# A state-space layer and a mixture of experts: indices of tiles without a run-time check, and a combine with a buffer per unit

**Trace summary.** How to read it: one execution, slowest core, us unless ns; L and a number is a source line. 1 busy time by engine, 2 the same in 40 slices (tenths; PEclk the granted TensorE clock), 3 DMA queues, 4 the chain that set the end, 5 groups by cost and what they waited for, 6 DMA issues and landing times. The chain is left out here.

```text
span 820.4 us, 12590 instructions
## 1 busy us (share of the span) xinstructions
PE 614.9 (75%) x3055; PEld 294.4 (36%) x3071; DVE 672.7 (82%) x1349; ACT 428.9 (52%) x886; POOL 561.6 (68%) x538
## 2 busy tenths in 40 slices
PE   9777889889877887887886747774319988888900
PEld 4322223323222222222321212211318878878800
DVE  4298999999999999999989999997326777777754
ACT  3757685765666567468474543341105444444424
POOL 4355876868888898899797789777644554444533
PEclk9889999999999999999997887767559999999965
DMA  3195384685589576576557548640036556555555
GB/s 89 42 215 129 85 197 103 163 189 125 135 206 259 119 165 144 138 164 161 116 133 166 117 110 198 149 102 27 27 105 160 171 163 172 163 171 161 162 153 167
DMA packets 60390, 117.39 MB, mean 143 GB/s; under 512 B 8816, under 2 KB 37296, under 8 KB 52256
## 3 DMA queue, kind: packets, MB, share of 16 engines
q1 hardware_dynamic: 54560, 107.20, 54.2%
q0 software_dynamic: 4320, 8.99, 3.4%
q10 hardware_dynamic: 1440, 0.40, 0.2%
HBM read 100.21 MB, written 16.35 MB: 142 GB/s over the span
## 5 line engine op out<-in xcount | busy, mean ns | idle before, releaser
L550 POOL TENSOR_TENSOR hc<-hs,Crep 128x1024 f32<-128x1024 f32 x128 | 300.8, 2357 | 95.1 <-DVE hs L1379 75.0
L1379 DVE TENSOR_TENSOR_SCAN hs<-bank,state,flow 128x512 f32<-128x512 f32 x256 | 312.7, 1266 | 16.8 <-ACT bank L1122 10.6
L1122 ACT ACTIVATE bank<-bank,negA 128x512 f32<-128x512 f32 x256 | 164.1, 659 | 184.1 <-PE bank L795 183.1
L795 PE MATMUL bank<-delta,sel 64*128 64x512 f32 x512 | 159.0, 700 | 84.4 <-DVE hs L1379 84.1
L1362 DVE TENSOR_TENSOR flow<-flow,bank 128x2048 f32<-128x2048 f32 x63 | 142.7, 2265 | 0.0
L1263 ACT ACTIVATE flow<-bank,b1T 128x128 f32<-128x128 f32 x284 | 81.1, 368 | 83.1 <-PE bank L985 75.3
L795 PEld LDWEIGHTS bank<-delta,sel 64*128 64x128 f32 x512 | 42.5, 201 | 178.4 <-DVE hs L1379 145.8
L985 PE MATMUL bank<-flow 128*128 128x128 f32 x568 | 81.8, 288 | 15.6 <-issue 12.6
L670 POOL DMA_INDIRECT results<-flow,idn x71 | 69.8, 983 | 33.7 <-issue 33.7
L804 PE MATMUL bank<-hc,kc 128*32 128x512 f32 x512 | 74.7, 658 | 9.9 <-POOL hc L550 9.9
L985 PEld LDWEIGHTS bank<-flow 128*128 128x128 f32 x568 | 70.4, 195 | 28.5 <-issue 20.1
(11 more groups left out here) (193 smaller groups left out, 795.7 us busy)
## 6 DMA issues: line engine op xcount, KB each, us to landing
flow<-du_d SPq DMA_DIRECT2D x63, 1024.0 KB
flow<-L_ffn_W SPq DMA_DIRECT2D x71, 256.0 KB
xg<-xs SPq DMA_DIRECT2D x71, 66.0 KB
hs<-results SPq DMA_DIRECT2D x16, 256.0 KB, 4.4
du_d<-du SPq DMA_DIRECT2D x28, 128.0 KB
xin<-L_attn_x SPq DMA_DIRECT2D x8, 256.0 KB, 3.0
out<-hc SPq DMA_DIRECT2D x8, 256.0 KB, 2.6
results<-flow,idn POOLq DMA_INDIRECT x71
```

Source lines behind the costliest of these rows:

```text
L550: nc.gpsimd.tensor_tensor(hc[:, Q % 2, two, :], hs[:, Q % 2, two, :], Crep[u % 3][:].unsqueeze(1).broadcast_to([P, 2, T]), ALU.mult).then_ ...
L795: ins = nc.tensor.matmul(dbank[2 * odd + i][:], sel[rows, odd, q % 4, :], delta[u % 2][rows, q // 4, :])
L1122: nc.scalar.activation(dbank[G % 4][:], dbank[G % 4][:], ACT.Exp, scale=negA[:, ch:ch + 1]).then_inc(s_ex, 1)
L1379: nc.vector.tensor_tensor_scan(hs[:, Q % 2, j, :], dbank[G % 4][:], flow[Q % 3][:, j, :], state[:, Q // QUADS % 2, Q % QUADS, j:j + 1], AL ...
```

**Old kernel.**

| what | value |
|---|---|
| time, median of 3 runs (lowest to highest) | 822.85 us (821.9 to 824.73) |
| the profiled execution: time, span | 822.21 us, 820.4 us |
| expert loop, first hidden product to last scatter's issue | 613.3 to 784 us; first to last output's end 168.6 us over 71 tiles |
| 700 to 780 us: PE, DVE, ACT, POOL busy | 71.41, 57.72, 38.35, 39.35 of 80 us |
| 700 to 780 us: granted clock, DMA share, GB/s | 1.00, 0.58, 164 |
| closest two transposes of tiles (640 to 648 us) | 1.90 us, PE |
| copies of two tiles on DVE (640 to 643 us) | 2.18 us apart |
| SyncE's queue, 600 us on: longest waits | 14.0 us for ACT in the combine, 12.2 us for the last scatters; none over 1.8 us in the expert loop |
| combine, from the first load's issue to the end | 786.4 to 820.4 us |
| 796 to 806 us: DMA share, GB/s | 0.87, 241 |

**Task.**

```python
def ffn(x, Wg, bg, W1, b1, W2, b2):          # x: 4096 tokens of 128
    scores = softmax(x @ Wg + bg)            # 8 experts
    topk_probs, topk_idx = top_k(scores, 2)
    h = gelu(einsum('nd,edh->enh', x, W1) + b1[:, None, :])      # 512 wide
    eo = einsum('enh,ehd->end', h, W2) + b2[:, None, :]
    sel = take_along_axis(transpose(eo, (1, 0, 2)), topk_idx[:, :, None], axis=1)
    return einsum('nk,nkd->nd', topk_probs, sel)

x = layernorm(x + mamba(x, ...))             # (2, 2048, 128), a scan over 2048 steps
out = layernorm(x + ffn(x, ...))
```

**Modification.** Every index is loaded by one helper, which declares the same bounds and leaves out the check of them at run time. In the combine each of the eight units has a buffer of its own (two more stretches of SBUF are used), so all 16 loads are issued before the first store, and no load waits for a sum. A partition holds four consecutive tokens, in the loads and in the stores, where it held tokens 128 apart: 2,048 B in one piece where there were four of 512 B.

```diff
--- before.py
+++ after.py
@@ -78,6 +78,10 @@
 
         def sem(name):
             return ctx.enter_context(nc.semaphore(name))
+
+        def index(entry, engine, most):
+            return nc.values_load(entry, engines=(engine,), min_val=0, max_val=most,
+                                  skip_runtime_bounds_check_because="the tables are made on the chip within these bounds")
 
         def after(eng, semaphore, value):
             if value > 0:
@@ -218,7 +222,9 @@
         fills = sb("fills", [P, E, WIDE])
 
 
-        ycomb = hs[:].rearrange("p a j t -> p (a j) t").rearrange("p (r k) (t d) -> p r k t d", k=2, t=TT)
+        ycomb = [hs[:, a, 2 * r:2 * r + 2, :].rearrange("p k (t d) -> p k t d", t=TT) for a in range(2) for r in range(2)]
+        ycomb += [pre[:, 2 * r:2 * r + 2, :].rearrange("p k (t d) -> p k t d", t=TT) for r in range(2)]
+        ycomb += [room[:].rearrange("p k (t d) -> p k t d", t=TT) for room in (relu, rest)]
         total = [hc[:, 0, r, :].rearrange("p (t d) -> p t d", t=TT) for r in range(4)]
         final = [hc[:, 1, r, :].rearrange("p (t d) -> p t d", t=TT) for r in range(4)]
         fst = [sb(f"fst{r}", [P, TT, 6]) for r in range(2)]
@@ -327,7 +333,7 @@
         e_yp = sem("output_weighed")
         e_sc = [sem(f"results_scattered{r}") for r in range(8)]
 
-        c_in = [sem(f"results_loaded{r}") for r in range(4)]
+        c_in = [sem(f"results_loaded{u}") for u in range(UNITS)]
         c_1 = sem("pair_added")
         s_fs2 = sem("ln2_stats")
         s_fa2 = sem("ln2_aggr")
@@ -443,17 +449,17 @@
 
             sp.wait_ge(s_plan, 1)
             for e in range(E):
-                r = sp.value_load(tail[0:1, e:e + 1], min_val=0, max_val=(E * REGION - 1) * P)
+                r = index(tail[0:1, e:e + 1], mybir.EngineType.SP, (E * REGION - 1) * P)
                 sp.dma_start(xs[bass.ds(r, P), :], fills[:, e, :]).then_inc(s_tail, 16)
             sp.wait_ge(s_plan, 14)
 
             def load_w1(n):
-                e = sp.value_load(etab[0:1, n:n + 1], min_val=0, max_val=E - 1)
+                e = index(etab[0:1, n:n + 1], mybir.EngineType.SP, E - 1)
                 after(sp, e_h, n - 3)
                 sp.dma_start(w1r[n % 4], W1.rearrange("e d h -> (e d) h")[bass.ds(e * P, P), :]).then_inc(e_w[n % 4], 16)
 
             def load_tile(n):
-                r = sp.value_load(rtab[0:1, n:n + 1], min_val=0, max_val=E * REGION + E - 1)
+                r = index(rtab[0:1, n:n + 1], mybir.EngineType.SP, E * REGION + E - 1)
                 after(sp, e_xT, n - 7)
                 after(sp, e_ob, n - 7)
                 sp.dma_start(xg[:, n % 8, :], xs[bass.ds(r * P, P), :]).then_inc(e_g[n % 8], 16)
@@ -473,26 +479,23 @@
                     load_tile(n + 3)
 
             def load_sum(u):
-                after(sp, c_1, u - 3)
                 for k in range(2):
-                    sp.dma_start(ycomb[:, u % 4, k], results[bass.ds(NTOK * k + T * u, T), :]
-                                 .rearrange("(t p) d -> p t d", p=P)).then_inc(c_in[u % 4], 16)
+                    sp.dma_start(ycomb[u][:, k], results[bass.ds(NTOK * k + T * u, T), :]
+                                 .rearrange("(p t) d -> p t d", p=P)).then_inc(c_in[u], 16)
 
             def store(u):
                 sp.wait_ge(s_fin, u + 1)
-                sp.dma_start(out[u % 2, bass.ds(u // 2 * T, T), :].rearrange("(t p) d -> p t d", p=P),
+                sp.dma_start(out[u % 2, bass.ds(u // 2 * T, T), :].rearrange("(p t) d -> p t d", p=P),
                              final[u % 4]).then_inc(s_out[u % 4], 16)
 
             for r in range(8):
                 sp.wait_ge(e_sc[r], 16 * ((MAXT + 7 - r) // 8))
             sp.wait_ge(s_hc, 2 * QUADS * UNITS)
             sp.wait_ge(s_y, QUADS * UNITS)
-            for u in range(4):
+            for u in range(UNITS):
                 load_sum(u)
             for u in range(UNITS):
                 store(u)
-                if u + 4 < UNITS:
-                    load_sum(u + 4)
             for r in range(4):
                 sp.wait_ge(s_out[r], 16 * (UNITS // 4))
 
@@ -1000,7 +1003,7 @@
             chosen = {}
             for n in range(MAXT + 2):
                 if n < MAXT:
-                    chosen[n] = pe.value_load(etab[0:1, n:n + 1], min_val=0, max_val=E - 1)
+                    chosen[n] = index(etab[0:1, n:n + 1], mybir.EngineType.PE, E - 1)
                     x_T(n)
                 if 1 <= n <= MAXT:
                     hidden(n - 1)
@@ -1266,7 +1269,7 @@
 
             act.wait_ge(s_plan, 14)
             for n in range(MAXT):
-                gelu(n, act.value_load(etab[0:1, n:n + 1], min_val=0, max_val=E - 1))
+                gelu(n, index(etab[0:1, n:n + 1], mybir.EngineType.Activation, E - 1))
             for u in range(UNITS):
                 act.wait_ge(s_fr2, 2 * u + 2)
                 after(act, s_out[u % 4], 16 * (u // 4))
@@ -1561,7 +1564,7 @@
             chosen = {}
             for n in range(MAXT + 2):
                 if n < MAXT:
-                    chosen[n] = dve.value_load(etab[0:1, n:n + 1], min_val=0, max_val=E - 1)
+                    chosen[n] = index(etab[0:1, n:n + 1], mybir.EngineType.DVE, E - 1)
                     x_evac(n)
                 if 1 <= n <= MAXT:
                     row_facts(n - 1)
@@ -1569,9 +1572,9 @@
                     finish_tile(n - 2, chosen[n - 2])
 
             def add_pair(u):
-                dve.wait_ge(c_in[u % 4], 32 * (u // 4 + 1))
+                dve.wait_ge(c_in[u], 32)
                 after(dve, s_fin, u - 3)
-                nc.vector.tensor_tensor(total[u % 4], ycomb[:, u % 4, 0], ycomb[:, u % 4, 1], ALU.add).then_inc(c_1, 1)
+                nc.vector.tensor_tensor(total[u % 4], ycomb[u][:, 0], ycomb[u][:, 1], ALU.add).then_inc(c_1, 1)
                 dve.wait_ge(c_1, u + 1)
                 after(dve, s_fa2, u - 1)
                 for t in range(TT):
```

**Effect.** The edit saved 4.0% of the run time.

The changed kernel takes 789.6 us (median of 4 runs, 789.16 to 791.61) against 822.51 us (821.9 to 824.73) of the kernel before, run beside it: a ratio of 0.960, with a 95% interval of 0.9575 to 0.9624. It is 32.9 us faster. The profiled execution took 791.61 us with a span of 789.9 us, 2 us more than the other three.

A forecast was written before the change was run, and what follows sets the result against it. The expert loop was taken as paced by SyncE's instructions, then by TensorE at about 2.07 us a tile. The loop's 21 us (0.30 us x 70) and the combine's 4 us gave 822.85 - 25 = 798 us, range 786 to 811 us.

The forecast's parts named there:

- SyncE as the pace: Expert loop: SyncE's two index loads and two issues a tile set the pace, falling from 2.23 to 1.7 us.
- VectorE close behind: Expert loop: VectorE nearly as slow as SyncE, falling from 2.18 to about 1.95 us a tile without its check.
- TensorE's own pace: Expert loop: TensorE sets the pace after the change, at about 2.07 us a tile, a gain of 21 us.
- Transfers would not hold: Expert loop: transfers, busy 58% before, would be at 67% after the change, with TensorE setting the pace.
- The way to a slower kernel that was feared most: Combine's first unit lands after 17 us instead of 4, loop stays transfer-paced and gains nothing: about 832 us; slower 0.02.
- The combine, 4 us: Combine: all loads at once and four-token packets let eight sums follow at 2.19 us, last at 805.7 instead of 810.0.

**Why the prediction was right in its direction and short in its size.**

The cause of the 32.9 us is, in the main, that SyncE no longer paces the expert loop, and that VectorE doesn't in its stead: the checks left out, without the new combine, gave 27.8 us of them. With the check left out on SyncE alone the kernel took 813.7 us instead of 822.3; with it kept on SyncE alone and left out everywhere else, 822.7 us; on SyncE and VectorE together, 795.0 us instead of 821.9; on all four engines, with the old combine, 794.5 us. The combine adds the rest, to 789.6 us.

1. **SyncE as the pace: right.** The prediction took it from two things, that SyncE's queue showed hardly a wait in the loop and that TensorE's hidden product had unexplained idle time before it and started soon after a W1 load was issued. Over the whole loop the traces say the same: before, a W1 load was issued 5.5 us after its buffer was free and 2.5 to 3.6 us before its use. The 2.23 us between two W1 loads that the prediction read was one pair; over tiles 5 to 65 they came every 2.38 us in the mean, which is the pace of the loop (2.36 us). The DMA's arrival is not named in the profile there, so the idle time reads "issue". The Trainium skill, in "Perfetto Trace Analysis", section "Summary: the profiler window per engine type", says that the profiled window of a DMA of this kind (HWDGE, its descriptors made in hardware) leaves out the movement of the data and the propagation of its semaphore. The trace agrees: the issue of W1 is 0.34 us long in the median, and the product that needs it began about 2.9 us after the issue's start. How far SyncE would fall, forecast at 1.7 us a tile, shows only indirectly, since it was no longer the pace: from 640 to 740 us it waited 5.3 us for buffers at 1.90 us a tile, so its own work took about 1.8 us (an estimate from these two).

2. **VectorE close behind: right.** It was forecast at 2.18 us a tile with its check, and with SyncE's checks alone gone the copies came 2.20 us apart. The idle time in front of the copy was 0.36 us with the check and is 0.07 us without it. The forecast of 1.95 us without it was never tested to the end, as TensorE is full at 1.90.

3. **TensorE's own pace: the term that was mis-sized.** The prediction took 2.07 us a tile. It gave no working for the figure, which lies near TensorE's busy time of 71.4 us in 80 (2.1 us a tile), although it had also seen two transposes 1.90 us apart. Measured: 1.90 us a tile where nothing disturbs the loop, and 1.97 us in the mean of tiles 5 to 65. The loop gave 26.0 us in the traces instead of 21, and by the medians, with the old combine, 27.8 us. The busy time of the products shrank once they followed each other closely: from 640 to 740 us it was 88.17 us for 712 products before, which is 2.11 us for a tile's 17, and 98.00 us for 869 after, 1.92 us for the same 17. The weight loads would have told: 80.27 us for 711 loads before is 1.92 us a tile, within 0.02 us of what came. The Trainium skill has this rule in "Perfetto Trace Analysis", section "Identifying the Most-Contended Engine": the busy share of the matmuls is no good measure of the headroom, that of the weight loads is a better one. The traces agree: 22% more products were done in the same 100 us, and the weight loads' busy share rose nearly as much, from 80% to 97%, where the products' rose only from 88% to 98%.

4. **Transfers would not hold: right.** Forecast at 67% busy in the loop, measured at 73%, with 204 GB/s instead of 167. Nothing waited for them, though all transfers of the loop run closer together. The way to a slower kernel that was feared most, the first unit of the combine landing with all 16 loads about 17 us after their issue, did not come: the first sum started 3.5 us after the first load's issue.

5. **The combine, 4 us: right in its size, and the buffers made it.** It went from 34.0 to 29.9 us. With eight buffers and all loads at once, but still four pieces of 512 B a partition, the whole kernel took 790.5 us, and no sum after the second waited. One piece of 2,048 B took the combine from 30.2 to 29.9 us in the profiled executions, which is within what one form of it varies. The prediction had named both for its 4 us. It had read only the last two units as late; in fact the fifth to the seventh each waited for their loads. Its sum came out partly because two errors cancelled: the first sum started 3.5 us after the first load's issue instead of 4.0, and the second came 2.9 us after it instead of 2.19. The Trainium skill, "DMA: Bandwidth & Descriptors" (section "Specifications"), puts the smallest transfer at line rate at 512 B. The trace differs, and the measurement decides: in the first 10 us of the combine the pieces of 512 B carried 244 GB/s and those of 2,048 B 292, and over the whole stage the DMA share was 0.79 and 0.58 at 209 and 211 GB/s. It brought no time that can be told from the spread, because VectorE at 2.19 us a unit sets the pace.

6. **What is left over.** The stages of the traces give 30.6 us and the medians 32.9. The profiled execution of the changed kernel was itself 2 us longer than its other runs (791.61 against 789.2 to 789.6), which is nearly all of that; the other 0.3 us are the kernel before's, whose profiled execution took 822.21 us against a median of 822.51.

**What to carry to other kernels.**

In a loop in which an engine reads addresses from memory, count its register instructions too, as they are not in its busy time: two checked index loads and two issues took SyncE 2.4 us a tile, more than any engine's arithmetic, and the sign was a queue that never waited while its DMAs were issued long after their buffers were free. Remove such a cost from every engine that is close to the limit at once: leaving the checks out on SyncE alone gave 8.6 us, on every engine but SyncE nothing, and on all four together 27.8. Where loads of a short last stage wait behind its stores, a buffer for each unit takes them out of the way if the room is free by then.

**What the runs showed of the hardware that had not been expected.**

- A run-time check of an index is 0.18 us of register operation and 0.02 us of assertion on VectorE, but the copy behind it moved by 0.29 us (0.36 to 0.07 us of idle time). On TensorE and ScalarE the same check, 0.15 and 0.02 us, cost nothing that shows: 795.0 us with it against 794.5 without, where the runs of one kernel lie 1.6 to 2.5 us apart.
- The copies of 512 B pieces reached 281 GB/s over 10 us once all were queued, where the ring of four buffers had shown at most 254 GB/s in a like stretch. Pieces of 2,048 B moved the same data at a DMA share of 0.58 where those of 512 B took 0.79.
- In all seven kernels, those before and after the change among them, VectorE's copies of tiles 54 and 55 (or 53 and 54) are 3.2 to 3.7 us apart, where 1.90 to 2.2 us is usual. In the changed kernel ScalarE and VectorE both come back from a gap there whose cause the profile gives as "remote":

```profile
720.49 2.17 ACT L1266 ACTIVATE flow<-bank,b1T 128x128 f32<-128x128 f32 x8 [3.48 <-remote]
```

  What it is was not tried, and stays open. Having it on both sides, the difference explained above does not rest on it.
